# Zero fill of the sorted buffers, moved from ScalarE's queue to SyncE's, behind the picture loads

### What does this kernel compute?

```python
x: (64, 3, 224, 224) float32, txt: (64, 77, 128) float32
patches = X.reshape(B, C, 8, 28, 8, 28).transpose(0, 2, 4, 1, 3, 5).reshape(B, 64, 2352)
tokens = jnp.einsum('bpi,hi->bph', patches, W) + b        # W: (128, 2352)
tokens = jnp.concatenate([cls, tokens], axis=1)
h = jnp.concatenate([tokens * pos_embed[None], txt], axis=1)   # (64, 142, 128)
# then: attention, a mixture of 8 experts, a second attention, 64 spline tiles
```

### What was edited?

The 14 zero stores leave ScalarE's program and stand in SyncE's, behind the loop that issues the picture loads, with a wait for all of them at the end. ScalarE raises `tok_ready` right behind the class row.

```diff
         @block.sync
         def _(sp):
...
                         sp.dma_start(x[:, g, s], io["x"][bass.ds(2 * it + g, 1), s].rearrange(
                             "o p k n -> (o p) k n")).then_inc(x_loaded[g][s], 16)
+            sp.wait_ge(zero_ready, 1)
+            nz = 0
+            for name in ("sorted0", "sorted1"):
+                flat = io[name].rearrange("(p r) d -> p (r d)", p=128)
+                for c in range(0, flat.shape[1], 2048):
+                    w = min(2048, flat.shape[1] - c)
+                    sp.dma_start(flat[:, c:c + w], zeros[:, :w]).then_inc(zeros_stored, 16)
+                    nz += 1
+            sp.wait_ge(zeros_stored, 16 * nz)
...
         @block.scalar
         def _(act):
...
             act.dma_start(h0[:, 0, :], cls[:, 0]).then_inc(rows_stored, 16)
-            act.wait_ge(zero_ready, 1)
-            nz = 0
-            for name in ("sorted0", "sorted1"):
-                flat = io[name].rearrange("(p r) d -> p (r d)", p=128)
-                for c in range(0, flat.shape[1], 2048):
-                    w = min(2048, flat.shape[1] - c)
-                    act.dma_start(flat[:, c:c + w], zeros[:, :w]).then_inc(rows_stored, 16)
-                    nz += 1
-
             act.sem_inc(tok_ready, 2)
...
-            act.wait_ge(rows_stored, 16 * (2 + nz))
+            act.wait_ge(rows_stored, 32)
```

More of the change, by code:

```diff
@@ L172, in patch_tokens @@
         cls_ready, rows_stored = sem("pt_cls_ready"), sem("pt_rows_stored")
-        zero_ready = sem("pt_zero_ready")
+        zero_ready, zeros_stored = sem("pt_zero_ready"), sem("pt_zeros_stored")
         zeros = net.sb(ctx, "pt_zeros", [128, 2048])
```

### Where does the old version spend its time?

The page is one execution under the profiler, slowest core; times in us unless marked ns, Lnnn a source line. Parts: engine busy times, 40 slices in busy tenths (PEclk is TensorE's granted clock), DMA queues, the critical chain, the costliest instruction groups (busy, mean ns, idle before and its releaser), DMA issues. The chain is left out here.

```text
span 3863.6 us, 61394 instructions
## 1 busy us (share of the span) xinstructions
PE 2543.5 (66%) x18970; PEld 1863.6 (48%) x18970; DVE 2337.3 (60%) x6480; ACT 1818.0 (47%) x6394; POOL 1616.6 (42%) x2683
## 2 busy tenths in 40 slices
PE   4957888888888888888888864296888502333320
PEld 1425556565656566565565644295666402222210
DVE  0016666767666666666666644164667625898981
ACT  0014444444444444444444431154767207988860
POOL 0023333333333333333333324302665276777767
PEclk8968888889888888888888875598899655555555
DMA  9910000000000000000000004222121322222215
GB/s 344 259 29 6 8 8 8 8 8 8 8 8 9 9 8 9 8 8 8 8 8 8 7 18 145 99 64 64 47 57 47 87 76 72 73 69 69 69 46 145
DMA packets 219008, 197.14 MB, mean 51 GB/s; under 512 B 18708, under 2 KB 207880, under 8 KB 214088
## 3 DMA queue, kind: packets, MB, share of 16 engines
q1 hardware_dynamic: 193160, 151.60, 13.7%
q10 hardware_dynamic: 16496, 23.63, 1.7%
q0 software_dynamic: 9088, 18.63, 1.7%
HBM read 130.78 MB, written 65.54 MB: 51 GB/s over the span
## 5 line engine op out<-in xcount | busy, mean ns | idle before, releaser
L1651 ACT ACTIVATE f_pieces<-f_hn,f_shift,f_slope 128x128 f32<-128x128 f32 x1088 | 428.9, 487 | 0.0
L1623 POOL TENSOR_SCALAR f_pieces<-f_hn,f_slope,f_shift 128x128 f32<-128x128 f32 x850 | 378.3, 465 | 0.0
L677 ACT ACTIVATE l_P<-l_ps,l_nb,l_rq 128x128 f32<-128x128 f32 x512 | 226.5, 462 | 187.4 <-DVE l_nb L540 187.4
L445 POOL TENSOR_SCALAR l_crs<-l_cms 71x4 f32<-71x4 f32 x64 | 12.2, 191 | 657.1 <-ACT l_cn L699 657.1
L1703 PE MATMUL f_y_ps<-f_w,f_hs 128*128 128x128 f32 x272 | 69.5, 437 | 322.2 <-DVEq L1807 322.2
L1757 DVE COPY_PREDICATED f_pieces<-f_bits,f_pieces 128x512 f32<-128x512 int32 (+3 forms) x170 | 239.5, 1409 | 19.3 <-DVE f_pieces L1747 7.7
L687 ACT ACTIVATE l_P<-l_ps,l_nb 128x142 f32<-128x142 f32 (+1 forms) x576 | 211.0, 377 | 64.5 <-DVE l_nb L646 37.8
L556 DVE TENSOR_TENSOR l_P<-l_P,l_rsum 128x426 f32<-128x426 f32 (+2 forms) x384 | 224.0, 583 | 13.2
L1703 PEld LDWEIGHTS f_y_ps<-f_w,f_hs 128*128 128x128 f32 x272 | 60.5, 327 | 330.5 <-issue 330.5
L250 PE MATMUL pt_ps<-pt_x,pt_w 112*128 112x512 f32 x336 | 150.0, 607 | 33.2 <-DMA pt_ident<-in_ident 33.2
L445 POOL TENSOR_SCALAR l_rstd<-l_mv 71x2 f32<-71x2 f32 x192 | 36.3, 189 | 319.2 <-DVE l_mv L495 319.2
(11 more groups left out here) (327 smaller groups left out, 7943.4 us busy)
## 6 DMA issues: line engine op xcount, KB each, us to landing
pt_x<-in_x SPq DMA_DIRECT2D x24, 1568.0 KB
f_w<-in_f_w SPq DMA_DIRECT2D x136, 144.5 KB
sorted<-pt_zeros ACTq DMA_DIRECT2D x13, 1024.0 KB, 39.4
f_x<-sorted SPq DMA_DIRECT2D x34, 256.0 KB
y<-f_y SPq DMA_DIRECT2D x34, 256.0 KB
f_x<-sorted SPq DMA_DIRECT2D x80, 64.0 KB
y<-f_y SPq DMA_DIRECT2D x80, 64.0 KB, 1.5
f_w_all<-in_f_w SPq DMA_DIRECT2D x8, 578.0 KB, 7.6
```

The lines of the kernel that those rows point to most:

```text
L677: ins = a_(P[:, l, TM * c:TM * c + TM], ps[l][:, k, TM * g:TM * g + TM], ACT.Exp, bias=nb[:, l, c:c + 1], scale=rq[:, l, 2 * g + k:2 * g + ...
L1623: line = lambda dst, src, a, b: gp.tensor_scalar(dst, src, a, b, ALU.mult, ALU.add)
L1651: return a_(dst, src, ACT.Identity, scale=a, bias=b)
```

### How long did it take before?

| What | Value |
|---|---|
| median of 3 runs | 3852.32 us (3838.72 to 3858.84) |
| the profiled execution | 3865.44 us, its span 3863.6 us |
| TensorE matmuls of the first stage (L250) | 336, busy 150.0 us |
| zero stores | 13 of 1024 KB and 1 of 512 KB |
| stretch of 20 to 40 us | PE busy 6.76, DMA share 1.02, 328 GB/s |
| stretch of 60 to 80 us | PE busy 3.76, DMA share 1.01, 395 GB/s |
| stretch of 120 to 140 us | PE busy 19.16, DMA share 1.01, 252 GB/s |
| stretch of 180 to 200 us | PE busy 19.15, DMA share 0.28, 79 GB/s |

### Did it help?

The kernel needs nearly the same time, 0.49% less.

The changed kernel takes 3833.15 us (median of 17 runs, 3820.1 to 3868.05), the kernel before 3852.16 us (17 runs, 3838.72 to 3868.56). The ratio is 0.9951, with a 95% interval of 0.9936 to 0.9966, so 13 to 25 us are gained. The forecast was 3832 us.

The account below looks back on a forecast made before the run. The prediction took TensorE to bound the first stage, apart from one stop. About 22.7 us saved, less up to 3 us given back to the zeros, made the stage 20 us shorter, later stages unchanged: 3832 us, range 3814 to 3850.

Parts of the forecast that it names:

- That TensorE's wait was worth its full length: First stage, behind the first group: removing TensorE's 22.76 us wait moves the seven later groups forward by about 22.7 us.
- That the wait came from the count raised behind the issuing: First transposes: ScalarE needs 42.13 us to issue 14 zero stores and only then raises the count they wait for.
- That the pictures keep up: First stage's picture loads: no new stop, 6.4 us per 1.6 MB load at about 252 GB/s, against some 6.6 us of use.
- The rival cause: First stage, from the experiments: zeros beside pictures on full DMA engines hold TensorE up, wherever they are issued; no chance given.
- That the zeros end at 195 to 200 us and give back up to 3 us: End of first stage: 14.16 MB of zeros at 405 GB/s need about 35 us behind the pictures, which land near 160.
- the prediction's strongest way to the other side: Zeros at 252 GB/s need 56 us, delay the last token stores, end about 220 us: 3856 us; no separate chance given.
- The sum: First stage: over at about 199 us, 20 us earlier, with up to 3 us of the 22.7 given back to the zeros.
- The 219.5 us: End of first stage: when TensorE's chain let the next stage start before the change; 196.8 was forecast after it.
- The time: Whole kernel: 3832 us; chances 0.55 for faster by over 0.5%, 0.42 for within 0.5%, 0.03 for slower.

### Why was the prediction right, and where its steps were not?

The main cause: as long as ScalarE issues the zeros, it comes late twice. Its program stands in the issue of 14 stores for 42.13 us and gives TensorE its first counts only then, so TensorE waits 22.76 us behind its first group. And its queue carries the token stores behind 14.16 MB of zeros. The change takes both away, and the stage, from the first picture matmul to the next stage, falls from 188.8 to 164.1 us. The whole kernel goes from 3852.16 to 3833.15 us, ratio 0.9951 (0.9936 to 0.9966).

- **That TensorE's wait was worth its full length.** Right. With the zeros behind the pictures, but ScalarE kept busy with 21 copies of 128x2048 before it raised the count, TensorE waited 22.67 us, the stage was 188.7 us long, and the time was that of before (ratio 0.9997, 0.9979 to 1.0015).
- **That the wait came from the count raised behind the issuing.** Right for the change and only half of the cause. The prediction named the count and the issuing, and did not look at the token stores that stood behind the zeros. With the count raised ahead of the zeros and all else as before, nothing was gained (ratio 1.0015, 0.9995 to 1.0036): TensorE waited 28.85 us at the fifth group instead of 22.76 us at the first. Its transposes need the third group's copy, and ahead of that copy ScalarE computed nothing for 54.70 us, until the token stores of the first two groups had landed. When in that kernel GpSimd issued the token stores on its own queue and the zeros stayed on ScalarE's, the gain was there (3830.03 us, ratio 0.9943, 0.9921 to 0.9965). The trace of before had a hint: the third group was copied at 152.70 us, after 51.75 us of waiting for token stores, only 4 us ahead of the transposes at 157.17 us that need it. The first wait hid the second.
- **That the pictures keep up.** Right: no matmul of the changed kernel but the first waits for a load. The margin that the prediction had, 6.4 us to load against 6.6 to use a load, is not in its rows, though: a group takes TensorE 19.5 us in the changed kernel (from 52.10 to 71.63 us) and not 19.8, so a load has 6.5 us, and the 8.53 MB in 35 us are 244 GB/s (252 only when divided by the busy share of 96.6%), which is also the pace at which TensorE uses the pictures up, 4.82 MB in 19.5 us. What the DMA engines could do for the pictures cannot be told from that. The rival cause, zeros that share the DMA engines with the pictures, was tried too. With the zeros on GpSimd's queue, in the same stretch as the pictures, the pictures still moved at 247 GB/s and no matmul but the first waited for them; the stage took 170.1 us and the kernel 3842.38 us (ratio 0.9975, 0.9956 to 0.9994). So sharing costs 6 us of the stage at most, and not 24.7. Whether it costs these is open: they begin with a wait for token stores that landed at 172.6 us, more than 25 us after the zeros were through.
- **That the zeros end at 195 to 200 us and give back up to 3 us.** The rate was right: 405 GB/s forecast, and 407 measured, or 422 when it is divided by the busy share as the forecast's was. So the zeros did not run at the pictures' 252 GB/s, which was the prediction's strongest way to the other side (and whose own sum, 56 us from 160 us on, ends at 216 us and not at 220). The end was earlier, just after 190 us, in a trace whose first matmul came 2.6 us earlier, and nothing was given back: from the last token stores' issue to the next stage it takes 4.73 us, 4.72 before. It was close, though. With 5.24 MB of zeros more behind the pictures the stage took 181.4 us and the gain was gone (ratio 1.0009, 0.9986 to 1.0031).
- **The sum.** The forecast was a gain of 20 us, from a stage that ends at 219.5 us before and at 199 us after. Three terms were off. The 219.5 us are the length of GpSimd's wait, which began 2.5 us into the span; the next stage began at 222.03 us, so the prediction took a duration for a point in time. From 222.0 us TensorE's chain would have come to 199.3 us by the prediction's own 22.7, inside its 195 to 200 us for the zeros' end, so that next to nothing was to be given back. The 3 us given to the zeros were not needed. And TensorE's half clock behind the stop, 2.2 us in the second group (20.41 us against 18.19) and 0.4 us in its transposes, was left out. Counted from the first matmul, the stage gained 24.7 us.
- **The time.** The medians differ by 19 us, and the interval reaches from 13 to 25 us. The forecast of 3832 us lies on the median, and that is luck in part: it stood for a gain of 20 us in a stage that gained 24.7, and the runs of one kernel spread over 30 us and more, so it says little of the terms above. What became of the other nearly 6 us of the stage, if anything, the times can't tell. Of the 41 us between the two traces' spans, 27 lie ahead of the next stage and the rest behind it, where nothing was changed.

The second half of the cause rests on how queues share the DMA engines. With the zeros on ScalarE's queue and the count raised ahead of them, 379 packets of the pictures' queue and 378 of ScalarE's passed in the same 20 us, and with pictures, zeros and tokens on three queues 392, 393 and 392. The Trainium skill, page "DMA: Bandwidth & Descriptors", section "Queues, rings and completion order", says that each engine goes round the queues "at *packet* granularity"; the traces agree. Large zero packets thus take their turn against the pictures until all are through, and what stands behind them on the same queue waits that long. Why the issuing itself, the first half, takes ScalarE 42.13 us is not shown: GpSimd issued the same stores in the same stretch in 7.57 us.

### What carries over to other kernels?

A bulk store that nobody waits for can still delay whatever its issuing engine does next and whatever is issued next on its queue; look for both, since taking away the first wait alone can bring out the second at the same price. Issue such stores behind the last urgent load on a queue that carries nothing urgent afterwards, or give the urgent small stores a queue of their own (3830.03 us here with the zeros left where they were and the count raised ahead of them). Then compare bytes over the measured rate with the time that is left: here 14.16 MB had room, and 19.4 MB had not. When a row gives the length of a wait, add its start before you use it as a point in time.

### What did the runs show of the hardware?

- Issuing is not free, and its price depends on where it stands: the same 14 zero stores took ScalarE 42.13 to 51.82 us beside the pictures, SyncE 18.54 us behind them, and GpSimd 7.57 us on its own queue beside the pictures. The cause is not shown.
- Busy DMA engines are not engines without room: they were busy for all of the time (share 1.00) at 252 GB/s with pictures and a few tokens, and as busy (1.02) at 398 GB/s with zeros and tokens beside the pictures, which lost nothing by it (244 and 247 GB/s).
- The same token stores moved in packets of 512 bytes on ScalarE's queue, and of 4 KB on GpSimd's (0.52 MB in 192 packets, 64 of them under 512 bytes). The first two groups' stores then landed within 17 us (from 88.80 to 105.18 us), against 45.63 us of waiting where ScalarE issued them and GpSimd's queue carried the zeros; zeros moved beside the pictures both times.
- When the packets of two queues are one for one, the smaller ones get little: 0.19 MB against 4.93 MB in 20 us, at 392 packets each.
